# Decay growth ahead of an eviction, two VectorE duties moved to Pool, and filler products dealt out anew

## The diff under test

A `lev` step is parted in two: the product (`lev`) and its eviction (`keep`). In each level the order is now product and eviction of the first pair, product of the second pair, `grow`, eviction of the second pair, and the weaving treats this group as one and places a pause of the same size behind it. The multiplication that makes the block decays goes from VectorE to Pool, behind Pool's two others, with a semaphore of its own, and the products no longer wait for it. The low weight parts (`w_lo`) are subtracted on Pool in place of VectorE. The split of x (`x_parts`) stands earlier in the list. Of the fillers, the weave of the second tile's inverse takes four in place of seven and the place ahead of it one in place of two; the rest stand one by one between the steps of chunks 4 and 5, and the last ones ahead of `Y` of chunk 5. The fillers around `inv0` stand ahead of it.

```diff
--- before.py
+++ after.py
@@ -124,7 +124,7 @@
 KEPT_PARTS = [(0, 0), (0, 1), (1, 0)]
 
 
-PAUSE = {"grow": 24}
+PAUSE = {"rest": 24}
 
 
 def cost(step):
@@ -149,12 +149,11 @@
 
     spread = []
     for i, steps in enumerate(lists):
-        spans = [PAUSE[s[0]] if s[0] in PAUSE else cost(s) for s in steps]
-        at = 0
-        for n, s in enumerate(steps):
-            at = sum(spans[:n]) + spans[n] / 2 if s[0] not in PAUSE else at
-            spread.append((at / sum(spans), i, s))
-    return [s for _, _, s in sorted(spread, key=lambda x: x[:2])]
+        steps = [s if isinstance(s, list) else [s] for s in steps]
+        spans = [sum(PAUSE[s[0]] if s[0] in PAUSE else cost(s) for s in group) for group in steps]
+        for n, group in enumerate(steps):
+            spread.append(((sum(spans[:n]) + spans[n] / 2) / sum(spans), i, group))
+    return [s for _, _, group in sorted(spread, key=lambda x: x[:2]) for s in group]
 
 
 def schedule():
@@ -197,16 +196,18 @@
         s = []
         for L in LEVELS:
             if L == LEVELS[0]:
-                s += [("lev", 0, pair) for pair in HEAD_PAIRS[T] if pair[0] in FULL_GROUPS]
-            s += [("lev", L, pair) for pair in HEAD_PAIRS[T]] + [("grow", L, T)]
+                for pair in HEAD_PAIRS[T]:
+                    s += [[("lev", 0, pair), ("keep", 0, pair)]] if pair[0] in FULL_GROUPS else []
+            one, two = HEAD_PAIRS[T]
+            s += [[("lev", L, one), ("keep", L, one), ("lev", L, two), ("grow", L, T), ("keep", L, two)], ("rest", L, T)]
         return s
 
 
     s = [("stats", 0), ("xnT", 0), ("stats", 1), ("mixin", 0), ("mix", 0), ("xnT", 1), ("miu", 0, "k"), ("mixin", 1),
          ("miu", 0, "w"), ("miu", 0, "a"), ("low", 0, "k"), ("mix", 1), ("miu3", "r"), *filler(1), ("miu", 0, "v"),
-         ("low", 0, "w"), *filler(2), ("low", 0, "a"), *filler(2), ("logit0",), ("route0",),
+         ("low", 0, "w"), *filler(2), ("low", 0, "a"), *filler(2), ("logit0",), ("x_parts",), ("route0",),
          ("proj", 0, "k"), ("proj", 0, "w"), ("proj", 0, "a"), *filler(1), ("proj", 0, "r"), ("norm", 0), *filler(1),
-         ("miu3", "g"), ("miu", 1, "k"), *filler(1), ("normb", 0), ("x_parts",), ("low", 0, "g"), ("miu", 1, "w"),
+         ("miu3", "g"), ("miu", 1, "k"), *filler(1), ("normb", 0), ("low", 0, "g"), ("miu", 1, "w"),
          ("proj", 0, "v"), *filler(1), ("proj", 0, "g"), ("miu", 1, "a"), *filler(1), ("miu", 1, "r"), *filler(1),
          ("miu", 1, "v"), *filler(1), ("miu", 1, "g")]
 
@@ -214,16 +215,15 @@
            ("proj", 1, "r"), ("proj", 1, "v"), ("proj", 1, "g")]
     s += weave(levels(0), own + filler(2) + [("normb", 1)])
 
-    s += [("inv0", 0), *filler(2), ("turn", 0), ("tok", 0), *filler(1)]
+    s += [*filler(2), ("inv0", 0), ("turn", 0), ("tok", 0), *filler(1)]
     s += weave(levels(1), inverse(0), filler(6))
 
-    s += [("inv0", 1), *filler(2), ("turn", 1), ("tok", 1), ("bonus",), *filler(2)]
-    s += weave(inverse(1), [(k, c) for c in range(NB) for k in "XUS"], filler(7))
+    s += [*filler(2), ("inv0", 1), ("turn", 1), ("tok", 1), ("bonus",), *filler(1)]
+    s += weave(inverse(1), [(k, c) for c in range(NB) for k in "XUS"], filler(4))
     s += [("Y", FIRST)]
 
-    n = len(fill)
-    s += [("X", NB), *filler(n // 4), ("U", NB), *filler(n // 4), ("S", NB), ("Y", NB),
-          ("X", NB + 1), *filler(len(fill) // 2), ("U", NB + 1), *filler(len(fill)), ("S", NB + 1), ("Y", NB + 1), ("gn", 0),
+    s += [("X", NB), *filler(1), ("U", NB), *filler(1), ("S", NB), ("Y", NB),
+          ("X", NB + 1), *filler(1), ("U", NB + 1), *filler(1), ("S", NB + 1), *filler(len(fill)), ("Y", NB + 1), ("gn", 0),
           ("X", NB + 2), ("gn_root", 0), later[0], ("U", NB + 2), ("gn_scale", 0), ("S", NB + 2), ("Y", NB + 2),
           ("X", NB + 3), ("f1", 0, 0), ("f1", 0, 1), ("zT", 0), later[1], ("U", NB + 3), ("o", 0), ("ln1", 0), ("ln1_root", 0),
           ("Y", NB + 3), ("ln1_norm", 0), ("gn", 1), ("x1T", 0), ("gn_root", 1), ("gn_scale", 1), ("qk", 0)]
@@ -810,6 +810,15 @@
                     pool.wait_ge(*made("root_ready", T + 1))
                     pool.tensor_tensor(bk[:, 0, tile_cols(T)], kn[:, tile_cols(T)], bk[:, 0, tile_cols(T)],
                                        ALU.mult).then_inc(*makes("ra_ready"))
+                if kind == "w_lo":
+
+                    which, k = arg
+                    i = split_no(which, k)
+                    pool.wait_ge(*made("W_rounded", i + 1))
+                    if i >= W_SLOTS:
+                        pool.wait_ge(*is_filled(split_names[i - W_SLOTS]))
+                    pool.tensor_tensor(W_parts[:, i % W_SLOTS, 1, :], (W1 if which == "hid" else W3)[:, cols(k)], W_parts[:, i % W_SLOTS, 0, :],
+                                      ALU.subtract).then_inc(*makes("W_split"))
                 if kind == "grow":
 
                     L, T = arg
@@ -817,7 +826,8 @@
                     for g in TILE_GROUPS[T]:
                         pool.wait_ge(*is_filled(f"lev{L}_{g}"))
                     if m:
-                        pool.wait_ge(*made(f"grown{T}", 4 * m))
+                        pool.wait_ge(*made(f"grown{T}", 3 * m))
+                        pool.wait_ge(*made(f"block_grown{T}", m))
                     G, F = TOK // (2 * L), P // (2 * L)
                     dv = halves_decay(L, T)
                     if T == 0:
@@ -829,6 +839,7 @@
                         pool.tensor_tensor(v, v, dv[:, :, 0:1].broadcast_to([P, G, L]), ALU.mult).then_inc(*makes(f"grown{T}"))
                     v = ra[:, 1, tile_cols(T)].rearrange("p (g h t) -> p g h t", h=2, t=L)[:, :, 1, :]
                     pool.tensor_tensor(v, v, dv[:, :, 0:1].broadcast_to([P, G, L]), ALU.mult).then_inc(*makes(f"grown{T}"))
+                    pool.tensor_tensor(block_decay[2 * L][:, T * G:(T + 1) * G], dv[:, :, 0], dv[:, :, 1], ALU.mult).then_inc(*makes(f"block_grown{T}"))
                 if kind == "bonus":
 
                     pool.wait_ge(*is_taken("bonus"))
@@ -983,7 +994,7 @@
                     T = arg[0]
                     act.wait_ge(*is_taken(f"normb{T}"))
                     act.activation(ra[:, 1, tile_cols(T)], kn[:, tile_cols(T)], ACT.Copy, scale=-1.0).then_inc(*makes("ra_ready"))
-                if kind == "lev" and arg[0] >= 32:
+                if kind == "keep" and arg[0] >= 32:
                     for g in arg[1]:
                         late_level(arg[0], g)
                 if kind == "inv" and arg[2] == "V":
@@ -1198,15 +1209,6 @@
 
                     dve.wait_ge(*made("x0_rounded", 1))
                     dve.tensor_tensor(x0_parts[:, 1, :], xnT[:, 1 + TOK:1 + 2 * TOK], x0_parts[:, 0, :], ALU.subtract).then_inc(*makes("x0_split"))
-                if kind == "w_lo":
-
-                    which, k = arg
-                    i = split_no(which, k)
-                    dve.wait_ge(*made("W_rounded", i + 1))
-                    if i >= W_SLOTS:
-                        dve.wait_ge(*is_filled(split_names[i - W_SLOTS]))
-                    dve.tensor_tensor(W_parts[:, i % W_SLOTS, 1, :], (W1 if which == "hid" else W3)[:, cols(k)], W_parts[:, i % W_SLOTS, 0, :],
-                                      ALU.subtract).then_inc(*makes("W_split"))
                 if kind == "stats":
                     T = arg[0]
                     dve.wait_ge(x_in[T], 16)
@@ -1277,7 +1279,7 @@
                     dve.wait_ge(*is_taken(f"r{T}"))
                     dve.scalar_tensor_tensor(out=rkx[:, f], in0=r_raw[:, f], scalar=W["x_time"], in1=kn[:, w],
                                              op0=ALU.mult, op1=ALU.mult).then_inc(*makes("rkx_ready"))
-                if kind == "lev" and arg[0] < 32:
+                if kind == "keep" and arg[0] < 32:
                     for g in arg[1]:
                         early_level(arg[0], g)
                 if kind == "grow":
@@ -1286,12 +1288,12 @@
                     for g in TILE_GROUPS[T]:
                         dve.wait_ge(*is_filled(f"lev{L}_{g}"))
                     if L > LEVELS[0]:
-                        dve.wait_ge(*made(f"grown{T}", 4 * LEVELS.index(L)))
+                        dve.wait_ge(*made(f"grown{T}", 3 * LEVELS.index(L)))
+                        dve.wait_ge(*made(f"block_grown{T}", LEVELS.index(L)))
                     dve.wait_ge(*made("decay_ready", T + 1))
                     dv, G = halves_decay(L, T), TOK // (2 * L)
                     v = bk[:, :, tile_cols(T)].rearrange("p s (g h t) -> p s g h t", h=2, t=L)[:, :, :, 0, :]
                     dve.tensor_tensor(v, v, dv[:, :, 1:2].unsqueeze(1).broadcast_to([P, 2, G, L]), ALU.mult).then_inc(*makes(f"grown{T}"))
-                    dve.tensor_tensor(block_decay[2 * L][:, T * G:(T + 1) * G], dv[:, :, 0], dv[:, :, 1], ALU.mult).then_inc(*makes(f"grown{T}"))
                 if kind == "inv0":
 
                     T = arg[0]
@@ -1344,7 +1346,7 @@
                     c = arg[0]
                     dve.wait_ge(consts, 1)
```

(6 more changed lines are left out.)

## The computation

```python
xn = layernorm(x)
# time mix: a scan over the tokens of each sequence, 2 heads of 64
decay = exp(w)
def step(S, (rt, dt, kt, vt, at, bt)):
    sa = einsum('bhij,bhj->bhi', S, at)
    S = S * dt[:, :, None, :] + sa[..., None] * bt[:, :, None, :] + vt[..., None] * kt[:, :, None, :]
    return S, einsum('bhij,bhj->bhi', S, rt)
# experts of layer 0: top 2 of 8, hidden 192
h = einsum('nc,ech->neh', xf, W1)
g = einsum('nc,ech->neh', xf, W3)
y = einsum('neh,ehc->nec', silu(h) * g, W2)
out = einsum('nec,ne->nc', y, comb)
x = x + timemix(xn) + experts0(xn)
xn = layernorm(x)
x = x + window_attention(xn) + (shared_ffn + experts1)(xn)      # 9 products of hidden 512
```

## Baseline

| | |
|---|---|
| time, median of 3 runs | 341.67 us (341.23 to 343.64) |
| profiled execution | 342.07 us, span 340.4 us on the slowest core |
| spans of the 8 cores | 325.6 to 340.4 us |
| granted TensorE clock, by core | 0.920 to 0.969 |
| TensorE busy | 296.4 us (87%) |
| VectorE busy | 191.0 us (56%) |
| ScalarE busy | 127.4 us (37%) |
| Pool busy | 101.8 us (30%) |

### One profiled run, no edit

The page is one execution under the profiler, slowest core; times in us unless marked ns, Lnnn a source line. Parts: engine busy times, 40 slices in busy tenths (PEclk is TensorE's granted clock), DMA queues, the critical chain, the costliest instruction groups (busy, mean ns, idle before and its releaser), DMA issues. The chain is left out here.

```text
span 340.4 us, 7460 instructions; the slowest of 8 cores (325.6 to 340.4 us)
## 1 busy us (share of the span) xinstructions
PE 296.4 (87%) x2826; PEld 241.8 (71%) x2826; DVE 191.0 (56%) x473; ACT 127.4 (37%) x299; POOL 101.8 (30%) x155
## 2 busy tenths in 40 slices
PE   6899979799596688999999998679968779999995
PEld 5424645468485587788888897468957678898995
DVE  4564576776977867264333045626754553646663
ACT  2345662266611002552312122444645422244431
POOL 7169465122610312158000002422222224242420
PEclk9999999999987979799995587878999978999999
DMA  7910000000000000000000006650000000000000
GB/s 164 312 53 3 1 0 2 1 1 2 0 4 0 3 2 2 2 0 4 4 2 0 2 0 173 184 199 4 2 0 2 1 0 3 17 2 0 2 2 15
DMA packets 3074, 9.95 MB, mean 29 GB/s; under 512 B 224, under 2 KB 1760, under 8 KB 2784
## 3 DMA queue, kind: packets, MB, share of 16 engines
q1 hardware_dynamic: 3040, 9.48, 9.4%
HBM read 9.22 MB, written 0.26 MB: 28 GB/s over the span
## 5 line engine op out<-in xcount | busy, mean ns | idle before, releaser
L1520 PE MATMUL bank<-x_parts,F_parts 128*128 128x256 f32 (+1 forms) x270 | 53.5, 333 | 11.4 <-DVE hid L1470 4.4
L1520 PE MATMUL bank<-experts,hid 128*128 128x128 f32 (+1 forms) x416 | 53.3, 293 | 1.6 <-DVE hid L1362 0.8
L1520 PEld LDWEIGHTS bank<-x_parts,F_parts 128*128 128x128 f32 x270 | 38.7, 197 | 19.1 <-issue 16.1
L1520 PEld LDWEIGHTS bank<-experts,hid 128*128 128x128 f32 (+1 forms) x416 | 49.5, 203 | 3.7 <-issue 2.5
L1087 ACT ACTIVATE act<-bank 128x512 f32<-128x512 f32 x36 | 21.9, 609 | 36.1 <-PE bank L1520 35.7
L863 POOL CAST F_parts<-mix_chain 128x512 fp32r<-128x512 f32 x12 | 7.3, 610 | 93.7 <-DMA mix_chain<-in_F 48.2
L1520 PE MATMUL bank<-ra,bk 64*128 64x128 f32 (+1 forms) x292 | 23.4, 303 | 6.6 <-DVE block_decay L1294 6.6
L1520 PEld LDWEIGHTS bank<-ra,bk 64*128 64x128 f32 x292 | 20.5, 211 | 8.9 <-DVE block_decay L1294 7.0
L1470 DVE SCALAR_TENSOR_TENSOR hid<-act,bank 128x512 f32<-128x512 f32 x36 | 24.4, 681 | 4.0 <-ACT act L1087 3.7
L1188 DVE COPY_PREDICATED A_layer<-level_mask,bank 128x512 f32<-128x512 int32 (+1 forms) x30 | 22.5, 822 | 4.9 <-issue 3.5
L1080 ACT ACTIVATE bk<-bank,neg_max 128x128 f32<-128x128 f32 x64 | 17.4, 383 | 18.3 <-DVE neg_max L1452 18.3
(11 more groups left out here) (235 smaller groups left out, 563.4 us busy)
## 6 DMA issues: line engine op xcount, KB each, us to landing
experts<-in_W SPq DMA_DIRECT2D x3, 768.0 KB, 13.9
experts<-in_F SPq DMA_DIRECT2D x1, 2304.0 KB, 13.1
mix_chain<-in_F SPq DMA_DIRECT2D x1, 1024.0 KB, 7.2
pack_proj<-in_pack_proj SPq DMA_DIRECT2D x1, 804.0 KB, 9.8
xd_inv<-in_F SPq DMA_DIRECT2D x1, 768.0 KB, 6.8
x_tile<-in_x SPq DMA_DIRECT2D x2, 256.0 KB, 3.8
mix_chain<-in_F SPq DMA_DIRECT2D x1, 512.0 KB, 3.9
pack_mix<-in_pack_mix SPq DMA_DIRECT2D x1, 485.0 KB, 7.7
```

The lines of the kernel that those rows point to most:

```text
L1520: return pe.matmul(dst, lhsT, rhs, start=start, stop=stop, skip_group_check=onto)
```

## Forecast, written ahead of the run

TensorE was taken to set the time. From 341.7 us, 8.5 of holes and 1.5 of clock came off, 2 for delayed transposes and 2 for redeal gaps went on: 335.7, called 336 us, 329 to 344 in 8 of 10 cases.

## Measured

Faster: a run takes 4.3% less time than it did.

The changed kernel takes 328.63 us (median), beside 341.45 us for the kernel before: a ratio of 0.957, 95% interval 0.9485 to 0.9657. A second measurement of the same kernel on another occasion gave 330.15 us beside 342.04 us, 0.964 (0.9567 to 0.9719). A time here is the median of all executions, while a ratio leaves out those in which one die ran at a lower clock than the other, so the two differ a little. The prediction said 336 us, 329 to 344.

A forecast was written before the change was run, and what follows sets the result against it.

The forecast's parts named there:

- What bounds: Whole span: TensorE, busy for 87%, sets the time; the change pays only by closing its holes or moving its clock.
- The holes as a whole: TensorE's waits for growth, x and low weight parts: 8.5 us of holes closed, before some comes back.
- Growth ahead: Levels: 5 of 8.8 us returned, about 2 at tile 1's first level, 1.5 at its second, 1.5 over the rest.
- the 2 us that the forecast had given back: Inverse products: delayed evictions on VectorE also delay the transposes they wait for, perhaps 2 us lost.
- x earlier: TensorE's 2.4 us wait for the low half of x: moving x_parts ahead returns some 2 us.
- Low weight parts on Pool: TensorE's 3.5 us wait for a weight part's low half: 1.5 returned, VectorE still having other work there.
- The gaps of the redeal: From 152 to 178 us, with four woven fillers instead of seven, TensorE shows gaps, perhaps 2 us lost.
- The clock: the step that failed: From 178 to 196 us, at granted clock 0.51: fillers between chunk steps bring the clock back sooner, credited 1.5 us.
- The way to the other side: Between 152 and 178 us, fewer fillers let the clock fall already: about 347 us; slower by over 1% given 0.13.

## Review

### Why the prediction was wrong

The main cause of the measured gain is TensorE's clock: about two thirds of the 12.8 us are products that ran at 2.4 GHz where they had run at 1.2. On the slowest core TensorE was busy 283.9 us in place of 296.4 for the same 2826 products, while its idle time fell by 2.2 us there and by 4.0 us on the median core. About half of the 12.5 us (6.4) lies in the second inverse and the chunks behind it: there the kernel before has a stretch at the lower clock (granted clock 0.51 over 21 us), and after the change it is 0.80 over 17 us. Another 3.2 us lie behind the chunks and 2.9 ahead of the second inverse. Two parts of the change each shorten the long stretch without the other: the new deal of the fillers (the products of the first experts, which fill gaps), and the growth (the multiplication by the decays between two levels) ahead of the second pair's eviction.

- **What bounds.** It was said that TensorE sets the time and that the change pays in its holes or in its clock. That holds, with the weights of the two the wrong way round.
- **The holes as a whole.** The forecast was 8.5 us closed and 2 given back, 6.5 net. In the three stages up to the end of the first inverse TensorE's idle time fell by 1.6, 1.9 and 1.7 us, 5.2 together. The size was a little too large, and the places were partly others.
- **Growth ahead.** It was priced mostly in the first two levels of tile 1 (3.5 of 5 us). There it gave nothing: with growth behind the eviction again this stage takes 47.1 us, with it ahead 47.3. Of the 6.6 us that TensorE waited for growth in this stage, 4.3 were gone with growth still behind, and in their place stood 5.3 us for the inverse's evictions (0.4 before), which come behind a whole level's evictions and growth since a level is woven in as one group. Growth ahead took the last 2.3 us of its wait, and some 1.1 to 1.7 us came back for it: 0.1 to 0.7 us more for the inverse's evictions and 1.0 us more ahead of the product behind the inverse's transpose. That is near the 2 us that the forecast had given back; what it did not have is the 4.9 us of new waits that stand there with growth behind too. That the grouping makes them is read from the rows; no run undoes it alone. In tile 0, where no inverse is woven in, growth ahead takes 2.5 us off its levels (31.6 to 29.1), 2.1 of it idle time. The remaining 1.5 us there are mostly a short fall of the clock in five cores of the kernel before (33.1 us at 0.95, 31.8 at 1.00); the block decays on Pool took at most the 0.2 us from 31.8 to 31.6.
- **x earlier.** 2 us were forecast; the idle time of its stage fell by 1.6, as a wait of 0.8 us for ScalarE came in place of the 2.4 us.
- **Low weight parts on Pool.** 1.5 us were forecast. Back on VectorE, they make two stages longer by 0.4 and 0.6 us (the second within the spread of the cores) and the kernel 331.27 us in place of 328.63 (330.15 in a second measurement). The order is right, but the hole of 3.5 us was also closed by the fillers moved around it: it is 2.2 us with the new deal alone.
- **The gaps of the redeal.** 2 us were forecast for the second inverse, with fewer fillers in it. Its idle time rose from 0.6 to 1.4 us.
- **The clock: the step that failed.** The new deal was credited with 1.5 us of clock, because two fillers were said to run in the stretch at 0.51 already without help, and growth ahead with none. The clock gave 8.8 us (12.8 less the 4.0 of idle time on the median core). The reading of the stretch was wrong twice. First, on the slowest core only one dense filler product lies in it, all at the lower clock (3.23 us from 179.72), and the next begins at 196.06, where the stretch ends: behind it the same four small products take 0.66 us in place of 1.11. Second, the 0.51 was taken for the state of the kernel, but it was that of five cores of eight (0.51 to 0.60); two others took 25.0 us for the same instructions of the chunks, one 26.6. On the slowest core inverse and chunks together took 27.4 + 34.0 = 61.4 us before and 25.4 + 30.2 = 55.6 after, with no less idle time. The slowest core sets the time, so the kernel before paid the bad case, and whatever ends it is worth up to 9 us.
- **What ended it.** The new deal alone, all else as before, gave 338.58 us (ratio 0.989) with 0.2 us less idle time: every core has a clock of 0.76 or 0.84 in the stretch where five had 0.51 to 0.60, though on two cores 17.0 us at 0.50 follow it, and from the second inverse to their end the slowest core gains 2.2 us. The other parts of the change with the old deal gave 324.80 us (ratio 0.951): 25.1 us for the chunks, no core below 0.92. Take growth ahead out of that kernel and it takes 337.58 us (ratio 0.984), with the long stretch back in five cores and 2.4 us more idle time. So once growth is ahead the new deal is not needed, and it costs: inverse and chunks take 25.4 + 31.8 = 57.2 us in the second measurement of the changed kernel (all cores within 0.1) against 27.4 + 25.1 = 52.5 with the old deal. The ratios, 0.951 (0.9375 to 0.9642) with the old deal and 0.964 (0.9567 to 0.9719), have intervals that overlap, so the stages show this and the times only point to it.
- **The way to the other side** was a clock that falls already within the second inverse, for lack of fillers. It did not come: the granted clock is 1.00 there on every core.

Why growth ahead keeps the long stretch away, though nothing behind the first inverse differs from the kernel with growth behind, was not settled. The rows show that the stretch begins where the clock falls within the eight small transposes at the second inverse's end or in the dense product just behind them, and that the small products of chunks 4 and 5 then run at half speed until the next dense one. Where the whole dense product ran at the lower clock but no transpose did (3.22 to 3.24 us for its 16 products: one core before, two with growth ahead and the old deal, one with growth behind), the clock was back behind it, and the stage took only 26.6 or 26.7 us. A fall within the transposes and one inside the dense product (2.82 to 2.87 us) both had the long stretch. The start of the transposes by itself does not decide: with growth behind and the old deal it was 170.0 us in a core that had the stretch and 170.1 us in one that had not. The Trainium skill, "TensorE: Matmul & The Clock Gate" (What's actually happening), says that the clock is granted by a monitor of recent activity, at 1.2 or at 2.4 GHz, and that its window runs free of the kernel's start. The two levels agree with the traces (a granted clock near 0.5 or at 1.00 in the stretch, and 3.23 against 1.80 us for the same 16 products); that the free-running window makes the two kinds of cores would fit, but no run here shows it.

### What to carry to other kernels

Look at the granted clock and the length of a stage on every core before pricing a low clock: where the same instructions take 25 us on some cores and 34 on others, the slowest core pays the bad case, and moving the stage in time or putting other products into it can win or lose more than the wait one meant to close. When an instruction is moved ahead in an engine's queue, ask who is served by the one it overtakes: where nothing else waited (tile 0) the stage became 2.5 us shorter, where an inverse waited too (tile 1) it did not become shorter. When steps are woven as one group, look at what is woven between the groups: its queue entries stand behind the whole group (5.3 us of waits for the inverse's evictions where 0.4 had been). And where several edits are made at once, take each out alone and in pairs, since their gains here did not add: growth ahead was worth 2.9 to 4.5 us beside the new deal and 12.8 beside the old one (11 by the ratios, each of which is against the kernel before on its own chip).

### What the runs showed of the hardware that was not expected

A multiplication of Pool's took nearly twice its time where VectorE multiplied at the same moment. The third growth of tile 0, first after, then with growth behind the eviction (timeline, core 4 of each):

```profile
63.69 0.68 DVE L1296 TENSOR_TENSOR bk<-bk,block_decay 128x512 f32<-128x512 f32 x1
63.69 1.21 POOL L841 TENSOR_TENSOR ra<-ra,block_decay 128x256 f32<-128x256 f32 x1
...
64.95 0.94 PE L1522 MATMUL bank<-bk,ra 64*128 64x128 f32 x12
```

```profile
63.15 0.67 POOL L841 TENSOR_TENSOR ra<-ra,block_decay 128x256 f32<-128x256 f32 x1
63.15 0.75 DVE L1199 COPY_PREDICATED A_layer<-level_mask,bank 128x256 f32<-128x256 int32 x2
...
63.81 0.81 DVE L1296 TENSOR_TENSOR bk<-bk,block_decay 128x512 f32<-128x512 f32 x1
```

Growth ahead makes the two engines multiply at the same time here, and the 1.21 us in place of 0.67 give part of it back: at that level TensorE's product starts at 64.95, just behind Pool. VectorE's eviction from PSUM at the same moment (63.15) did not slow Pool. The Trainium skill, "GPSIMD Engine Reference" (8. Key points), says that Pool shares its SBUF interfaces with VectorE and that they contend when a VectorE instruction has two SBUF inputs; the trace agrees, with the 1.21 against 0.67 us above.
